# Layer 3's table activation: a clamped argument for the threshold at zero, and hidden units summed in pairs

### What is the reference?

```python
def wsilu(x):                      # _BK: 17 breakpoints from -2 to 2, one of them 0.0
    xh = x.astype(jnp.float16)
    idx = jnp.clip(jnp.searchsorted(_BK, xh, side='left') - 1, 0, _A.shape[0] - 1)
    quad = _A[idx] * xh * xh + _B[idx] * xh + _C[idx]
    return jnp.where(xh < _BK[0], 0.0, jnp.where(xh >= _BK[-1], xh, quad))

h = wsilu(conv1x1(x, dc0_w, dc0_b))
h = conv1x1(depthwise3x3(h, dc2_w, dc2_b), dc3_w, dc3_b)
out = h + x
f = wsilu(conv1x1(out, ffn0_w, ffn0_b))        # 32 -> 128 channels
f1, f2 = jnp.split(f, 2, axis=1)
f = conv1x1(f1 + f2, ffn2_w, ffn2_b)           # 64 -> 32 channels
out = (f + out + x) * quant_step
```

### What was edited?

The threshold at -2 takes the place of the one at 0 in the table, so that all coefficients begin at zero below -2, and the last comparison and multiplication are not needed. What the threshold at 0 did is done by a new term: VectorE writes the argument clamped to -2..0 (`keep_negative`), and TensorE adds it to the sum, scaled by a constant (`negative`). The constant of the table is added where the sum is read out, so ScalarE's seeds and the two clearing matmuls go. Hidden units 2 and 3, and 4 and 5, each share one bank of C; a pair has one read-out (the first on ScalarE, the second on VectorE) and one projection. The arguments of the hidden units are made by 32x32 tiles, two units together, with the parity rotated for the second pair, and those of units 5 and 3 are made ahead of unit 2's addition to B. The first activation's chunk 0 is read out on ScalarE. Some waits and the layout of weights follow from this.

```diff
--- before.py
+++ after.py
@@ -117,12 +117,15 @@
        0.33179, 0.33203, 0.33252, 0.96826]
 CONST = [-0.04077, -0.10498, -0.14258, -0.11292, -0.03668, -0.00039, -0.00039, -0.03674, -0.11359, -0.14172, -0.14819,
          0.40454, 0.4165, 0.44238, 0.48633, 0.02046]
-NTHR = len(BREAKS) - 1
+NIL = BREAKS.index(0.0)
+THRS = [b for b in BREAKS if b != 0.0]
+NTHR = len(THRS)
 THR_SETS = NTHR // 4
...
+FPAIRS = GROUPS_F // 2
...
+    return (u - FIRST_F) // 2
+
+
+def opens(u):
+
+    return u < FIRST_F or (u - FIRST_F) % 2 == 0
+
+
+def closes(u):
+
+    return u < FIRST_F or (u - FIRST_F) % 2 == 1
+
+
+def c_bank(u):
+
+    return C_BANKS[u if u < FIRST_F else pair_of(u)]
+
+
+def sums_before(u):
+
+    return u if u < FIRST_F else FIRST_F + pair_of(u)
 
 
 VEC = ["go", "bo", "gp", "bp", "g1", "b1", "g2", "b2", "g3", "b3", "g4", "b4", "l1b1", "l1b2", "c1b", "c2b", "mb",
        "qb", "kb", "vb", "d0b", "d2b", "d3b", "f2b", "quant", "f0b0", "f0b1", "f0b2", "f0b3", "d0b4", "f0b4", "f2b4", "c0",
-       "t0", "t1", "t2", "t3", "eps"]
+       "t0", "t1", "t2", "t3", "eps", "c0x2"]
 VCOL = {n: i for i, n in enumerate(VEC)}
...
+    "l3": {"d0": 128, "d0r": 128, "f0": GROUPS_F * 32, "f0r": 2 * 128, "f2": FPAIRS * 128},
 }
 
...
@@ -927,12 +951,6 @@
 
             tab = tab_sb[:, :].rearrange("p (a i m) -> p a i m", a=3, i=THR_SETS)
 
-            def clear(bk):
-
-                nc.tensor.matmul(psum[:, bk, 0:IDLE], zeros[:, 0:128], zeros[:, :], start=True, stop=True)
-                return nc.tensor.matmul(psum[:, bk, IDLE:CW], zeros[:, 0:128], zeros[:, 0:CW - IDLE], start=False,
-                                        stop=True, skip_group_check=True)
-
...
-                g = F_ORDER[u - FIRST_F]
-                return W["f0"][:, 128 * g:128 * (g + 1)]
+            def f_arguments(*units):
+
+                for p in range(4):
+                    q = slice(32 * p, 32 * p + 32)
+                    for u in units:
+                        g, to = F_ORDER[u - FIRST_F], 32 * ((p + pair_of(u)) % 4)
+                        mm = nc.tensor.matmul(psum[to:to + 32, ARG_BANKS[u], 0:CW], W["f0"][q, 32 * g:32 * g + 32],
+                                              x4[q, :], start=True, stop=True, skip_group_check=True)
+                return mm
 
             def table(u, coef, bk, s):
 
                 n = unit_width(u)
                 for j in range(4):
                     mm = nc.tensor.matmul(psum[32 * j:32 * j + 32, bk, 0:n], tab[:, coef, s, :],
-                                          masks[:, u % 2, s, j, 0:n], start=(coef < 2 and s == SET_ORDER[0]),
+                                          masks[:, u % 2, s, j, 0:n],
+                                          start=(s == SET_ORDER[0] and (coef < 2 or opens(u))),
                                           stop=(coef == 0 and s == SET_ORDER[-1]), skip_group_check=True)
                 return mm
 
-            def add16(src, bk, u):
+            def add16(src, bk, u, scaled=0):
                 n = unit_width(u)
                 for j in range(4):
-                    mm = nc.tensor.matmul(psum[32 * j:32 * j + 32, bk, 0:n], ident16[:, 32 * j:32 * j + 32],
+                    mm = nc.tensor.matmul(psum[32 * j:32 * j + 32, bk, 0:n],
+                                          ident16[:, 128 * scaled + 32 * j:128 * scaled + 32 * j + 32],
                                           src[:, u % 2, 0:n], start=False, stop=True, skip_group_check=True)
                 return mm
 
@@ -981,29 +1007,36 @@
 
             def close_c(u):
                 pe.wait_ge(S["t3_ready"], u + 1)
-                add16(t3, C_BANKS[u % 2], u).then_inc(S["c_mm"], 1)
+                add16(t3, c_bank(u), u).then_inc(S["c_mm"], 1)
 
             def constants(u):
 
-                pe.wait_ge(S["seeded"], u + 1)
+                if u == FIRST_F:
+                    pe.wait_ge(S["f_act"], 1)
+                elif u >= FIRST_F and opens(u):
+                    pe.wait_ge(S["f_dve"], 1)
                 for s in SET_ORDER:
-                    table(u, 2, C_BANKS[u % 2], s)
-
-            def project(u):
-
-                n = u - FIRST_F
-                g = F_ORDER[n]
+                    table(u, 2, c_bank(u), s)
+
+            def negative(u):
+
+                pe.wait_ge(S["neg_ready"], u + 1)
+                add16(xneg, c_bank(u), u, scaled=1)
+
+            def project(n):
+
                 for k, (r0, nr) in enumerate(OUT_CHUNKS):
-                    pe.wait_ge(S["f_ready"], u + 1 + (k if u == UNITS - 1 else 0))
+                    if n == 0:
+                        pe.wait_ge(S["f_act"], 2)
+                    else:
+                        pe.wait_ge(S["f_dve"], k + 2)
                     for j in range(4):
                         mm = nc.tensor.matmul(psum[32 * j:32 * j + 32, F2_BANKS[k], 0:nr * HALF],
-                                              W["f2"][:, 128 * g + 32 * j:128 * g + 32 * j + 32],
-                                              fout[:, n, cols(r0, nr)], start=(n == 0), stop=(u == UNITS - 1),
+                                              W["f2"][:, 128 * n + 32 * j:128 * n + 32 * j + 32],
+                                              fout[:, n, cols(r0, nr)], start=(n == 0), stop=(n == FPAIRS - 1),
                                               skip_group_check=True)
                     mm.then_inc(S["f2_mm"], 1)
 
-            clear(C_BANKS[0])
-            clear(C_BANKS[1]).then_inc(S["c_clear"], 1)
             pe.wait_ge(S["in_l3"], 16)
             pe.wait_ge(S["in_tab"], 16)
             pe.wait_ge(S["in_fix"], 16)
@@ -1031,10 +1064,12 @@
             for s in SET_ORDER:
                 table(0, 1, B_BANKS[0], s)
             close_b(0)
+            negative(0)
             slopes(1, SET_ORDER[:2])
             close_c(0)
             slopes(1, SET_ORDER[2:])
             constants(1)
+            negative(1)
 
             pe.wait_ge(S["d23_w"], 1)
             w = d23[:, :, :].rearrange("p (o j) m -> p o j m", o=4)
@@ -1050,14 +1085,14 @@
                                           skip_group_check=True)
                 return mm
 
-            pe.wait_ge(S["f_ready"], 1)
+            pe.wait_ge(S["f_act"], 1)
             conv_part(0, 0)
             close_b(1)
             conv_part(0, 1)
             conv_part(0, 2)
             close_c(1)
             conv_part(0, 3).then_inc(S["d2_mm"], 1)
-            pe.wait_ge(S["f_ready"], 2)
+            pe.wait_ge(S["f_dve"], 1)
             for o in range(3):
                 conv_part(1, o)
             conv_part(1, 3).then_inc(S["d2_mm"], 1)
@@ -1070,8 +1105,7 @@
                     if k == 1:
                         mm.then_inc(S["rep_mm"], 1)
             whole = slice(0, CW)
-            for u in (FIRST_F + 2, FIRST_F):
-                arguments(u, f_weights(u), x4, whole, whole).then_inc(S["h_mm"], 1)
+            f_arguments(FIRST_F + 2, FIRST_F).then_inc(S["h_mm"], 1)
             pe.wait_ge(S["rep_act"], 2 * FIRST_F + 2)
             pe.wait_ge(S["rep_dve"], 2 * FIRST_F + 2)
             for j in range(4):
@@ -1088,24 +1122,26 @@
             for s in SET_ORDER:
                 table(FIRST_F, 1, B_BANKS[FIRST_F], s)
             constants(FIRST_F)
+            pe.wait_ge(S["rep_dve"], 2 * FIRST_F + 3)
+            pe.wait_ge(S["rep_act"], 2 * FIRST_F + 3)
+            f_arguments(FIRST_F + 3, FIRST_F + 1).then_inc(S["h_mm"], 1)
             close_b(FIRST_F)
-            pe.wait_ge(S["rep_dve"], 2 * FIRST_F + 3)
-            arguments(FIRST_F + 3, f_weights(FIRST_F + 3), x4, whole, whole).then_inc(S["h_mm"], 1)
-            pe.wait_ge(S["rep_act"], 2 * FIRST_F + 3)
-            arguments(FIRST_F + 1, f_weights(FIRST_F + 1), x4, whole, whole).then_inc(S["h_mm"], 1)
+            negative(FIRST_F)
             pe.wait_ge(S["rep_dve"], 2 * FIRST_F + 4)
             for u in range(FIRST_F + 1, UNITS):
                 slopes(u, SET_ORDER[:2])
                 close_c(u - 1)
+                if opens(u):
+                    pe.wait_ge(S["rep_act"], 2 * FIRST_F + 4)
+                    pe.wait_ge(S["xh_ready"], arguments_ready(FIRST_F + 1))
                 slopes(u, SET_ORDER[2:])
                 constants(u)
                 close_b(u)
-                if u == FIRST_F + 1:
...
-                    pe.wait_ge(S["xh_ready"], arguments_ready(u))
-                    pe.wait_ge(S["rep_act"], 2 * u + 2)
-                project(u - 1)
+                negative(u)
+                if opens(u):
+                    project(pair_of(u) - 1)
             close_c(UNITS - 1)
-            project(UNITS - 1)
+            project(FPAIRS - 1)
...
@@ -1436,31 +1471,30 @@
                 nc.vector.scalar_tensor_tensor(t3[:, u % 2, 0:n], psum[:, B_BANKS[u], 0:n], first_b, xh[:, u, 0:n],
                                                ALU.add, ALU.mult).then_inc(S["t3_ready"], 1)
 
-            def finish(u):
-                dve.wait_ge(S["c_mm"], u + 1)
-                if u < FIRST_F:
```

(144 more changed lines are left out.)

### Where does the old version spend its time?

How to read it: one execution, slowest core, us unless ns; L and a number is a source line. 1 busy time by engine, 2 the same in 40 slices (tenths; PEclk the granted TensorE clock), 3 DMA queues, 4 the chain that set the end, 5 groups by cost and what they waited for, 6 DMA issues and landing times.

```text
span 140.3 us, 3699 instructions; the slowest of 8 cores (139.1 to 140.3 us)
## 1 busy us (share of the span) xinstructions
PE 125.9 (90%) x1569; PEld 72.4 (52%) x1569; DVE 87.7 (63%) x213; ACT 70.9 (51%) x142; POOL 30.0 (21%) x47
## 2 busy tenths in 40 slices
PE   4996889999696969999999888999999999899981
PEld 2643666667243434435445866475357665256540
DVE  6279953064940057587784564495895983997972
ACT  4456771054446478877683107362210851977500
POOL 8717800000000000000000782100096004503000
PEclk9999999999999999999999999999999999999999
DMA  4799960000000000000000000000000000134001
GB/s 109 162 259 333 303 241 7 0 5 2 2 0 5 0 0 0 0 0 0 0 5 0 5 0 5 0 0 5 0 0 0 2 5 5 36 83 115 5 0 57
DMA packets 3983, 6.15 MB, mean 44 GB/s; under 512 B 880, under 2 KB 2752, under 8 KB 3968
## 3 DMA queue, kind: packets, MB, share of 16 engines
q1 hardware_dynamic: 3600, 5.51, 13.8%
q0 software_dynamic: 192, 0.40, 1.1%
q10 hardware_dynamic: 176, 0.02, 0.1%
HBM read 4.92 MB, written 0.20 MB: 36 GB/s over the span
## 4 chain that ended last, share of the span: by engine, by line
PE 76%; DVE 14%; ACT 4%; issue 3%; DMA 2%; DVEq 0%; ACTq 0%
PE psum L716 24%; PE psum L954 8%; PE psum L534 4%; PE psum L839 3%; PE psum L546 3%; PE psum L910 3%; PE psum L795 2%; PE psum L654 2%; DMA qk_weights<-qk 2%; PE psum L540 2%; PE psum L1048 2%; PE psum L999 2%; PE psum L821 2%; PE psum L939 2%; PE psum L962 2%
## 5 line engine op out<-in xcount | busy, mean ns | idle before, releaser
L716 PE MATMUL psum<-keys_and_wv_then_pairs,w_w 128*64 128x392 f32 (+4 forms) x144 | 25.5, 506 | 1.3 <-DVE keys_and_wv_then_pairs L1248 1.1
L484 POOL TENSOR_SCALAR map_c<-keys_and_wv_then_pairs,vectors 32x392 f32<-32x392 f32 (+1 forms) x8 | 6.6, 825 | 61.2 <-DVE keys_and_wv_then_pairs L1285 60.6
L716 PEld LDWEIGHTS psum<-keys_and_wv_then_pairs,w_w 128*64 128x64 f32 x144 | 11.6, 135 | 14.5 <-issue 11.6
L546 PE MATMUL psum<-idle_zeros 128*128 128x256 bf16 x85 | 14.2, 298 | 1.1 <-DVE table_warmer L1113 1.1
L954 PE MATMUL psum<-reached,act_tables 128*32 128x392 f16 (+2 forms) x288 | 12.7, 306 | 0.5 <-DVE reached L1422 0.4
L716 PE MATMUL psum<-keys_and_wv_then_pairs,w_dw 128*64 128x336 f32 (+2 forms) x48 | 8.6, 506 | 2.2 <-ACT keys_and_wv_then_pairs L1568 1.1
L546 PEld LDWEIGHTS psum<-idle_zeros 128*128 128x128 bf16 x85 | 7.9, 106 | 4.6 <-issue 2.2
L1271 DVE TENSOR_SCALAR keys_and_wv_then_pairs<-psum,vectors 64x392 f32<-64x392 f32 (+5 forms) x15 | 8.2, 548 | 2.3 <-PE psum L716 2.2
L954 PEld LDWEIGHTS psum<-reached,act_tables 128*32 128x32 f16 x288 | 6.6, 96 | 5.8 <-DVE reached L1422 2.3
L1611 ACT ACTIVATE keys_and_wv_then_pairs<-psum,vectors 64x392 f32<-64x392 f32 (+5 forms) x15 | 7.8, 519 | 2.9 <-PE psum L716 2.7
L1625 ACT ACTIVATE keys_and_wv_then_pairs<-psum 64x392 f32<-64x392 f32 (+5 forms) x15 | 6.5, 435 | 4.4 <-PE psum L716 4.2
(11 more groups left out here) (207 smaller groups left out, 240.4 us busy)
## 6 DMA issues: line engine op xcount, KB each, us to landing
w_l<-pack_l SPq DMA_DIRECT2D x1, 768.0 KB, 11.1
w_dw<-pack_dw SPq DMA_DIRECT2D x2, 256.0 KB, 8.3
w_gate<-pack_gate SPq DMA_DIRECT2D x1, 464.0 KB, 7.9
x_windows<-xw SPq DMA_DIRECT2D x2, 196.0 KB, 3.4
x_parity<-xp SPq DMA_DIRECT2D x1, 392.0 KB, 5.4
near_products<-xq SPq DMA_DIRECT2D x1, 392.0 KB, 6.7
weighted<-argument SPq DMA_DIRECT2D x4, 98.0 KB, 2.6
weighted<-argument POOLq DMA_DIRECT2D x4, 98.0 KB, 2.8
```

What stands on the lines that cost most here:

```text
L484: nc.gpsimd.tensor_scalar(inner(PC, r0, nr)[at:at + 32], src[:, first:first + nr, 1 + q:1 + q + SIDE - 1:2], V[lanes, VCOL["vb"]:VCOL["vb" ...
L546: nc.tensor.matmul(psum[:, bk, 0:IDLE], zeros[:, 0:128], zeros[:, :], start=True, stop=True)
L716: mm = nc.tensor.matmul(psum[MAIN[h], bk, 0:n * SIDE], w[:, x, h, :], maps[h][:, span(h, first, n, entries), x:x + SIDE], start=(x == 0 an ...
```

### What were the times without the change?

| | before |
|---|---|
| median of 3 runs | 142.29 us |
| lowest, highest | 142.1, 142.56 us |
| span of the profiled execution, slowest core | 140.3 us |
| spans of the eight cores | 139.1 to 140.3 us |
| PE, DVE, ACT, POOL busy | 125.9, 87.7, 70.9, 30.0 us |
| TensorE clock granted to that core | 0.998 of full speed |

### Faster or slower?

Run time went up by 0.57%.

| | before | after |
|---|---|---|
| median | 142.35 us (10 runs) | 143.11 us (10 runs) |
| lowest, highest | 141.86, 144.52 us | 142.35, 143.59 us |
| ratio to before | | 1.0057, 95% interval 1.0038 to 1.0077 |
| span of the profiled execution, slowest core | 140.3 us | 141.3 us |
| PE, DVE, ACT busy | 125.9, 87.7, 70.9 us | 124.3, 86.9, 69.1 us |

The ratio compares fast executions alone; the one of 144.52 us, 1.9% above the fastest of its kernel, is not among them.

A forecast was written before the change was run, and what follows sets the result against it. The prediction took the last layer as a relay between VectorE and TensorE, both nearly full. Second activation -0.75 + 0.05 + 0.2 = -0.5 us, first activation +0.4, together -0.1 us: 142.2 us, range 141.4 to 143.0.

The forecast's parts named there:

- the delay of the first activation: First activation, unit 1: clamp after the a-product plus its addition on TensorE make the depthwise conv and all behind 0.4 us later.
- the loss in the later hidden units: Second activation: VectorE waits until about 1.0 us, then makes the clamp (0.24); a loss of 0.1 us, twice.
- the clamp of the first hidden unit: Second activation, at the argument matmuls: the clamp on VectorE eats about 0.05 us of the saving there.
- the end of the layer: After the later hidden units, up to the output: the prediction's sum has no term for it.
- the tiles: Second activation, argument matmuls holding TensorE 1.5 us: as eight 32x32 tiles they run side by side, so 0.75 us comes back.
- The strongest way of ending slower: Second activation: argument tiles run in two groups, taking 1.5 us again, now ahead of the addition to B; 143.0 us.
- The rest of the second activation: Second activation, whose forecast sum was -0.75 + 0.05 + 0.2 = -0.5 us, tiles included.
- The projections and seeds that went: Seeds and clears were not on the path; one projection of 0.66 us less per pair leaves TensorE, mostly as slack.

### Why was the prediction wrong?

The prediction said 142.2 us, likeliest no change, with at most 143.0; the kernel took 143.11 us beside 142.35 before, a ratio of 1.0057 (1.0038 to 1.0077). It named the right parts and the right places, but summed them to -0.1 us where the last layer became 0.60 us longer. The step that failed is the size of its terms: the delay of the first activation (0.4 written, 0.70 measured), the loss in the later hidden units (0.2 and 0.32), the clamp of the first hidden unit (0.05 and 0.17) and the end of the layer (nothing and 0.08) were all too small. Two of the terms do not follow from its own rows either: these give 0.59 instead of 0.4 for the first activation and 0.64 instead of 0.75 for the tiles, and with them its sum is +0.2 us.

**The main cause.** VectorE and TensorE wait for each other step by step in the last layer. The clamp (the argument cut to -2..0) stands behind the a-product (A*x), and TensorE's next step waits for the clamp itself (first activation) or for the masks that VectorE makes after it (hidden units). The finish, the old last comparison and multiplication, had run while VectorE had to wait for the table's sums, and cost nothing. The time of the last layer, from its first step on VectorE to the first write of the output, shows what each part is worth (the eight cores of each kernel agree within 0.03 us):

| kernel | last layer | measured ratio to before |
|---|---|---|
| before | 29.25 us | |
| before, with the argument tiles alone | 28.55 us | 0.9981 (0.9960 to 1.0001) |
| changed | 29.85 us | 1.0057 (1.0038 to 1.0077) |
| changed, clamp ahead of the a-product in the first activation | 29.39 us | 1.0022 (1.0003 to 1.0042) |
| changed, the same in three of the four hidden units too | 29.13 us | 1.0001 (0.9984 to 1.0017) |
| changed, with an operation like the old finish added in these three | 29.85 us | 1.0043 (1.0021 to 1.0064) |

The clamp's place costs 0.72 us, and that decides between a slower kernel and an equal one. The added operation of 0.55 us did not move the a-product by more than 0.01 us, so the removal of the finish had brought nothing. The tiles gave 0.70 us, and the rest of the change took 0.58 us of it back even with the clamp in the better place, which is why the kernel without the loss is equal to the old one and not faster.

**First activation: forecast +0.4 us, measured +0.70.** The clamp was forecast to end 7.09 us after the layer's first step and ended at 7.06. That is in part luck: the a-product came 0.12 us later, because the clamp of the first chunk pushed the second chunk's masks back by 0.12 (4.75 us after the layer's first step instead of 4.63); this was not in the prediction. It was made up for by a clamp of 0.20 us instead of 0.26, which started 0.28 us after the a-product's start and not 0.36. From there to the conv the prediction's own numbers (clamp ready at 115.1, conv before at 114.61, 0.1 for the addition) give a delay of 0.59, and 0.4 was written down; the measured start came 0.62 later (7.22 against 6.60 us). Another 0.06 us is the new read-out of the second chunk, a plain addition of 0.42 us in place of a finish of 0.36.

The clamp moved ahead of the a-product brought 0.45 us back. In the chain of waits of the changed kernel:

```profile
114.69 0.13 DVE negative_argument L1480
114.82 0.04 issue
114.86 0.27 PE psum L987 x4
115.13 0.38 PE psum L1083 x8
```

and of the kernel with the clamp moved in both activations, where the addition starts in a running stream:

```profile
114.38 0.09 PE psum L987 x4
114.47 0.36 PE psum L1083 x8
```

The same four matmuls hold the chain 0.27 us in the first and 0.09 in the second. With the 0.24 us that TensorE had been idle ahead of them that is 0.42 of the 0.43 us by which the conv's start moved (7.22 to 6.79 us). The Trainium skill, page "TensorE: Matmul & The Clock Gate", section "Step-by-step: what each phase is for", says that a matmul that stands alone pays a fixed part on top of its columns, which back-to-back ones hide; the two rows agree in direction.

Of the 0.70 us, 0.25 stayed with the clamp moved: 0.12 are the masks of the second chunk, which start at 4.75 us there too, 0.06 the read-out, and the remaining 0.07 is close to the 0.09 of the second chunk's addition.

**The argument tiles: forecast -0.75 us, measured -0.69.** The prediction took the length of four row tiles, 0.94 us, as its measure; from 1.58 us that saves 0.64, and 0.75 was written down, so the near hit is in part luck. The matmuls went from 1.51 to 0.82 us in the chain of waits. Alone in the old kernel they shortened the layer from 29.25 to 28.55 us. The strongest way of ending slower that the prediction named, that the tiles would run in two groups and take 1.5 us again, did not happen: the kernel became slower by another way. The Trainium skill, page "TensorE: Matmul & The Clock Gate", section "Part 3: Packing small matmuls — row/col tiling", says that matmuls on different 32x32 tiles of the array run at the same time; the trace agrees: the sixteen instructions took 0.89 us in all, where one after the other, at the 0.39 us of each of the four full-array ones before (1.58 us), they would take about 6.3 us.

**The later hidden units: forecast +0.1 us each, measured +0.16.** The prediction counted that VectorE could start the a-product 1.0 us after the last mask started, once the finish no longer held it. It measured 1.15 us in both kernels. The old finish ended just when the table was ready, so VectorE's timeline looked like an engine without any idle time although it was waiting for the table; the clamp then came on top with 0.17 from its start to the next masks', and the a-product comes every 3.34 us instead of every 3.18. Two periods give 0.32 instead of 0.2 us.

**The rest of the second activation.** The forecast was -0.5, the measured difference -0.10 us, and it adds up from the starts in the timelines. The a-product of unit 2 comes 0.17 later, as the clamp of unit 2, the first hidden unit, stands ahead of VectorE's copies of the next argument (0.17 us from its start to theirs; forecast 0.05). From there to the a-product of unit 3 it is 0.67 less (4.03 to 3.36, the tiles), then 0.32 more over two periods, and 0.08 more to the end, mostly the read-out of the last unit (0.43 against 0.37 in the chain). The projections and seeds that went gave nothing on the path, as forecast.

### What carries over to other kernels?

An engine without idle time in the timeline can still be waiting: an operation that ends just when the awaited result arrives is free, and its removal leaves a wait of about its own length (0.53 us for an operation of 0.56 here). Before replacing such an operation, find the result that the next one needs, and put what comes new into that gap, ahead of the dependent operation and not behind it; here three swaps of the new operation with the dependent one in front of it made the last layer 0.72 us shorter and took the ratio from 1.0057 to 1.0001. Whether an operation is free in this way can be tried: add one like it whose result nobody uses, and see whether the next one moves (here by 0.01 us at most). Independent 32-row, 32-column matmuls packed side by side did pay where TensorE was the one waited for: 0.70 us of the last layer.

### What did the runs show beyond expectation?

Four small matmuls of 196 columns held the chain 0.27 us behind an idle TensorE and 0.09 us in a running stream, so a wait of 0.24 us cost 0.43 us of the conv's start. A tensor_scalar of 196 columns from PSUM to SBUF took 0.42 us, longer than the scalar_tensor_tensor with a second input that it replaced (0.36). And the part of the measured time outside the slowest core's span, 1.80 to 1.82 us on average in five kernels, was 2.31 us in the one with the argument tiles alone, whose span was the shortest, and there it varied from 1.77 to 3.44 us; its cause is open.
